# Products of 64 and 32 rows in alternating row groups in a token-mixing and expert kernel

## The chip, the cores and the metric

The kernel runs on one core of one Trainium2 chip. The metric is device microseconds of one execution, and a time is the median of several runs. The core has a matrix engine (TensorE, PE in the rows; its weight loads are listed apart as PEld), a vector engine (VectorE, DVE), an activation engine (ScalarE, ACT), a general one (GpSimd, POOL), and a queue engine (SyncE, SP) that issues transfers. Each works through its own list of instructions in order, and they wait for each other by semaphores.

## The reference

For each of 16 images with 64 channels and 128 x 128 pixels, three layers follow each other. All arithmetic is 32-bit floating point.

```python
# 1. deformable attention: 1024 queries an image, 8 sampled points a query
q_feat = bilinear_sample(feature_map, ref)              # 4 corners a point
off = gelu(layer_norm(q_feat @ W_o1 + b_o1)) @ W_o2 + b_o2
sampled = bilinear_sample(feature_map, ref + off)       # gathered pixels
out = softmax(q . (sampled @ W_k)) applied to (sampled @ W_v)
h = concatenate([out, txt], axis=1)                     # 1024 + 77 tokens
# 2. token mixer, on the normalised tokens
uB = inputs @ B                                         # 64 -> 256 states ("drive")
all_h = scan(a * h + uB);  lds_out = all_h @ C
h = h + sum_i(M_i @ shifted tokens) + lds_out shifted
# 3. six experts, the two best of each token, on the normalised tokens
h1 = relu(x @ expert_w1 + b1);  h2 = relu(h1 @ expert_w2 + b2)
h = h + sum over the chosen two of weight * (h2 @ expert_w3 + b3)
```

## The kernel before

The 1024 queries of an image are 8 tiles of 128; with the text there are 9 tiles of tokens. The work is a software pipeline over images (called batches): in the body of batch b the sampling of batch b goes on together with the mixer of batch b-1, the experts of batch b-2, and the rest of the experts of batch b-3. A body has eight slots, one for each tile of queries. Every engine has its list written out by hand for the eight slots (`before` and `after` for PE and ACT, `slot_chains` for DVE).

Sampling: POOL issues 64 gathers a batch (line 412), eight for each tile, into `G`, which has one place for each tile of a batch. It starts a batch when DVE has written the row numbers `idx` (line 1074), which DVE does in slot 4 of the body of the batch before. PE turns the gathered samples (line 463), ACT moves them out, PE projects them to keys and values (line 475), and DVE computes scores and weighted sums from them. PE may not project the next tile before DVE has read the values (`av_done`).

Tokens are on the free axis in three chunks of 384 for mixer and experts, and channels on the partitions. Three products have a short contraction:

- drive (line 509): `bst`, 64 channels, times `X2`, for two halves of the 256 states. The upper 64 rows of `bst` are zeros, so that all 128 rows are contracted. `X2` holds the tokens in its lower 64 partitions, and the same shifted by one token in its upper 64.
- the experts' first layer (line 575): `w1` for three pairs of experts, times `X3`. The upper half of both is zero.
- gate spreading (line 588): `sel`, a 0/1 matrix for each pair that copies a pair's two gates to 64 partitions each, times the turned gates `gT`, of which six partitions are not zero.

So every product of the kernel uses the whole array of 128 x 128. A product of 384 columns is two instructions in the trace (two passes).

The results of these three, of the experts' second layer (line 579), of the router's first (line 549) and of the experts' last (lines 600 and 602) share `ring`, two PSUM banks used in turn in the order of `RING_USES`. Before a product, `ring_free` waits until the bank's last result has been read, by ACT (lines 809 and 825) or DVE (lines 1207, 1312 and 1322). So the product before the last must have been read when the next one starts.

In the order of PE, a body has these ring products of 64 or 32 live rows: in slot 0 the first layer of chunk 2 (three) and one gate; in slot 1 two gates; in slot 2 one gate; in slot 3 the first layer of chunk 0 and two drives, and later two drives; in slot 4 the first layer of chunk 1, and later two drives; in slot 5 two gates, and later one; in slot 7 two gates.

Of the kernel before, what the change touches and what calls it, by code (L numbers as in the profile page):

```python
# [25 lines left out]
ALU = mybir.AluOpType  # L26
ACT = mybir.ActivationFunctionType
AX = mybir.AxisListType

P = 128  # L30
BATCH, CH, IMG = 16, 64, 128
# [12 lines left out]
EXPERTS = 6  # L44
PAIRS = EXPERTS // 2
ROUTER_H = CH // 2
TOKT = 9
# [47 lines left out]
def bank(*use):  # L95
    return PLACE[use] % 2
# [20 lines left out]
OFFSET_STEPS = 33  # L117
CORNER_STEPS = 4
SHARES = 2
NORM_STEPS = 26  # L120
ROUTE_STEPS = 19

# [6 lines left out]
def build(nc, fm_rows, qcorn, txt, wtab, reftab, ident_in, rank_in, wqo_in, wkv_in, bo1_in, lng_in,  # L129
          lnb_in, wo2_in, bo2_in, a_in, h0_in, bst_in, cst_in, mt_in, rw1_in, rb1_in, rw2_in,  # L130
          w1_in, b1_in, w2_in, b2_in, w3_in, b3_in, sel_in, out):
    with ExitStack() as ctx:
        def sb(name, shape, dt=F32):
            return ctx.enter_context(nc.sbuf_tensor(name, shape, dt))
# [18 lines left out]
        bo2 = sb("bo2", [P, OFFSETS])  # L153
        decay = sb("decay", [P, SHALVES])
        state0 = sb("state0", [P, SHALVES])
        bst = sb("bst", [P, STATES])
        cst = sb("cst", [P, SHALVES, NW])
        mt = sb("mt", [P, TAPS // 2, NW])
        rw1 = sb("rw1", [P, P])
# [5 lines left out]
        b2 = sb("b2", [P, PAIRS])  # L165
        w3 = sb("w3", [P, PAIRS, NW])
        b3 = sb("b3", [P, NW])
        sel = sb("sel", [P, PAIRS, P])

        SAMPLING_CONSTS = [(corner_w, wtab), (wqo, wqo_in), (bo1, bo1_in), (lng, lng_in), (lnb, lnb_in),  # L170
                           (bo2, bo2_in), (ref_pix, reftab), (ident, ident_in), (wo2, wo2_in), (wkv, wkv_in)]
# [47 lines left out]
        X2 = sb("X2", [P, PAD + PADW + 2])  # L219
        states = sb("states", [P, SHALVES, PADW + TAPS])  # L220
        h1 = [sb(f"h1_{k}", [P, TOKT, CH]) for k in range(2)]
        x2n = sb("x2n", [P, TOKT, P])
        X3 = sb("X3", [P, PADW])
        rh = sb("rh", [P, PADW])
        r1 = sb("r1", [P, TOKT, EXPERTS])
# [166 lines left out]
        @block.gpsimd  # L392
        def _(pool):

            nc.gpsimd.memset(H[0][:], 0.0).then_inc(cleared, 1)
            nc.gpsimd.memset(H[1][:], 0.0).then_inc(cleared, 1)
            nc.gpsimd.memset(X2[:], 0.0).then_inc(cleared, 1)
            nc.gpsimd.memset(states[:], 0.0).then_inc(cleared, 1)
            nc.gpsimd.memset(X3[:], 0.0).then_inc(cleared, 1)
            nc.gpsimd.memset(gates[:], 0.0).then_inc(cleared, 1)  # L400
            nc.gpsimd.memset(x2n[:], 0.0).then_inc(cleared, 1)
            nc.gpsimd.memset(batch_row[:], 0.0).then_inc(cleared, 1)

            def body(b, par, nxt, nxt2):
                pool.wait_ge(idx_ready, b + 1)
                for t in range(TILES):

                    if due((b - 1) * TILES + t + 1):
                        pool.wait_ge(t_full, 2 * ((b - 1) * TILES + t + 1))
                    pool.sem_inc(pool_passed, 1)  # L410
                    for k in range(POINTS):
                        nc.gpsimd.indirect_dma_start(  # L412
                            out=G[:, t, k * 4 * CH:(k + 1) * 4 * CH], out_offset=None, in_=fm_rows,
                            in_offset=bass.IndirectOffsetOnAxis(ap=idx[par][:, t * POINTS + k:t * POINTS + k + 1], axis=0),
                        ).then_inc(gather_in[t], 16)

            schedule(pool, lambda: None, body, lambda: None)
# [2 lines left out]
        @block.tensor  # L420
        def _(pe):
            pe.wait_ge(sampling_consts_in, 16 * len(SAMPLING_CONSTS))
            pe.wait_ge(cleared, 8)

            def queries(b, half):

# [75 lines left out]
            def drive(b, s, c):  # L502

                pe.wait_ge(x2_ready, s * CHUNKS + c + 1)
                w = min(CW, SEQ - c * CW)
                for v in range(SHALVES):
                    use = ("drive", c * SHALVES + v)
                    ring_free(b, *use)
                    nc.tensor.matmul(ring[:, bank(*use), 0:w], bst[:, v * P:(v + 1) * P],  # L509
                                     X2[:, PAD + c * CW:PAD + c * CW + w], start=True, stop=True).then_inc(mixer_full, 1)  # L510

            def mix(b, s, c, tiles, nxt, experts):

# [23 lines left out]
            def turn_x3(f, c):  # L537
                pe.wait_ge(x2n_ready, f * TOKT + CT * (c + 1))
                if c > 0:
                    pe.wait_ge(x3_ready, f * CHUNKS + c)  # L540
                for j in range(CT):
                    mm = nc.tensor.transpose(pB[:, j * P:(j + 1) * P], x2n[:, c * CT + j, :], ident[:])
                mm.then_inc(x3_turned, 1)

            def router_hidden(b, f, c):
# [23 lines left out]
            def experts_up(b, f, c, layer, pairs=range(PAIRS)):  # L569

                for m in pairs:
                    use = (f"up{c}", PAIRS * layer + m)
                    ring_free(b, *use)
                    if layer == 0:
                        nc.tensor.matmul(ring[:, bank(*use), 0:CW], w1[:, m, :], X3[:, c * CW:(c + 1) * CW],  # L575
                                         start=True, stop=True).then_inc(full_of(*use), 1)
                    else:
                        pe.wait_ge(read_of(f"up{c}", m), reads(f, f"up{c}", m))
                        nc.tensor.matmul(ring[:, bank(*use), 0:CW], w2[:, m, :], a1[:, m, :],  # L579
                                         start=True, stop=True).then_inc(full_of(*use), 1)  # L580

            def spread_gates(b, f, c, pairs):

                pe.wait_ge(gT_ready, f * CHUNKS + c + 1)
                for m in pairs:
                    use = (f"gate{c}", m)
                    ring_free(b, *use)
                    nc.tensor.matmul(ring[:, bank(*use), 0:CW], sel[:, m, :], gT[:, c * CW:(c + 1) * CW],  # L588
                                     start=True, stop=True).then_inc(full_of(*use), 1)

            def experts_down(b, f, c):
# [146 lines left out]
        @block.scalar  # L738
        def _(act):
            act.wait_ge(sampling_consts_in, 16 * len(SAMPLING_CONSTS))  # L740
            act.wait_ge(cleared, 8)

            def queries_out(b, par):
                for half in range(2):
# [41 lines left out]
            def normalize2(s, par, tiles):  # L786
                act.wait_ge(norm_ready, 2 * s + 2)
                for t in tiles:
                    nc.scalar.activation(x2n[:, t, 0:CH], h1[par][:, t, :], ACT.Identity, bias=nmr[1][:, t:t + 1],
                                         scale=rstd[1][:, t:t + 1]).then_inc(x2n_ready, 1)  # L790

            def move_x2(s, c):
# [4 lines left out]

            def move_x3(f, c):
                act.wait_ge(x3_turned, f * CHUNKS + c + 1)
                nc.scalar.activation(X3[0:CH, c * CW:(c + 1) * CW], pB[0:CH, 0:CW], ACT.Copy).then_inc(x3_ready, 1)  # L800

            def move_gates(f, c):
                act.wait_ge(gates_turned, f * CHUNKS + c + 1)
# [123 lines left out]
        @block.vector  # L927
        def _(dve):
            dve.wait_ge(sampling_consts_in, 16 * len(SAMPLING_CONSTS))
            dve.wait_ge(cleared, 8)  # L930
            V = nc.vector


            V.tensor_scalar(bo2[:], bo2[:], OFFSET_SCALE, None, ALU.mult).then_inc(cleared, 1)
            dve.wait_ge(cleared, 9)
            V.tensor_tensor(ref_pix[:], ref_pix[:], bo2[:].unsqueeze(1).to_broadcast([P, TILES, OFFSETS]),
                            ALU.add).then_inc(cleared, 1)
            dve.wait_ge(cleared, 10)

            hidden_shape = [P, TILES, OFFCH]  # L940

# [278 lines left out]
            def spread(x):  # L1220
                return x[:].unsqueeze(2).to_broadcast(wide)
# [66 lines left out]
            def route_gates(f):  # L1288

                base = f * ROUTE_STEPS  # L1290
                dve.wait_ge(route_exp, 2 * f + 2)
                V.tensor_scalar(t9c[:], t9b[:], 1.0, None, ALU.add).then_inc(route_step, 1)
                yield
                dve.wait_ge(route_step, base + 16)
                V.reciprocal(t9c[:], t9c[:]).then_inc(route_step, 1)
                yield
                V.tensor_tensor(r1[:], top2[:], spread(t9b), ALU.mult).then_inc(route_step, 1)
                yield
                dve.wait_ge(route_step, base + 18)
                V.tensor_tensor(r1[:], r1[:], top1[:], ALU.add).then_inc(route_step, 1)  # L1300
                yield
                dve.wait_ge(route_step, base + 19)
                V.tensor_tensor(gates[:, :, 0:EXPERTS], r1[:], spread(t9c), ALU.mult).then_inc(gates_ready, 1)
                yield

            def gate_units(f, c, pairs):
# [142 lines left out]
def _constants():  # L1449
# [6 lines left out]
    gy, gx = np.meshgrid(_REF_COORD, _REF_COORD, indexing="ij")  # L1456
    pix = np.stack([gx.reshape(-1), gy.reshape(-1)], -1).reshape(TILES, P, 1, 2)
    reftab = np.broadcast_to(pix, (TILES, P, HEADS, 2)).reshape(TILES, P, OFFSETS).transpose(1, 0, 2)
    sel = np.zeros((P, PAIRS, P), np.float32)
    for e in range(EXPERTS):  # L1460
        sel[e, e // 2, (e % 2) * CH:(e % 2 + 1) * CH] = 1.0
    return {
        "wtab": wtab,
        "reftab": np.ascontiguousarray(reftab).astype(np.float32),
# [6 lines left out]
def _layout(x, txt, L0_tok_W_q, L0_tok_W_k, L0_tok_W_v, L0_tok_W_o1, L0_tok_b_o1, L0_tok_ln_g,  # L1471
# [14 lines left out]
    def padded(shape, *parts):  # L1486
        a = np.zeros(shape, np.float32)
        for at, part in parts:
            a[at] = part
        return a  # L1490
# [4 lines left out]
    every = lambda v: np.broadcast_to(v, (P,) + v.shape)  # L1495
    mt = padded((2, CH, TAPS // 2, NW), (s[..., :CH], L0_attn_M.transpose(2, 1, 0).reshape(TAPS // 2, 2, CH, CH).transpose(1, 2, 0, 3)))
    pair = lambda v: v.reshape(PAIRS, P).T
    w1 = padded((P, PAIRS, 2, CH), (s[:CH], L0_ffn_expert_w1.reshape(PAIRS, 2, CH, CH).transpose(2, 0, 1, 3)))
    w2 = padded((2, CH, PAIRS, 2, CH), *[(s[e, :, :, e], L0_ffn_expert_w2[e::2].transpose(1, 0, 2)) for e in range(2)])
    w3 = padded((2, CH, PAIRS, NW), (s[..., :CH], L0_ffn_expert_w3.reshape(PAIRS, 2, CH, CH).transpose(1, 2, 0, 3)))  # L1500
    return {
# [4 lines left out]
        "bo1_in": every(L0_tok_b_o1), "lng_in": every(L0_tok_ln_g), "lnb_in": every(L0_tok_ln_b),  # L1506
        "bo2_in": every(L0_tok_b_o2),
        "a_in": L0_attn_A.reshape(SHALVES, P).T, "h0_in": L0_attn_h0.reshape(SHALVES, P).T,
        "bst_in": padded((P, STATES), (s[:CH], L0_attn_B)),
        "cst_in": padded((P, SHALVES, NW), (s[..., :CH], L0_attn_C.reshape(SHALVES, P, CH).transpose(1, 0, 2))),  # L1510
        "mt_in": mt.reshape(P, TAPS // 2, NW),
        "rw1_in": padded((P, P), (s[:CH, :ROUTER_H], L0_ffn_router_w1)),
# [23 lines left out]
```

## Time and profile before

| | |
|---|---|
| median of 3 runs | 1609.45 us (1608.92 to 1614.27) |
| profiled execution, its own time | 1606.34 us |
| its span, first to last instruction | 1604.5 us |
| mean granted TensorE clock | 0.974 |
| PE, DVE, POOL, ACT busy | 89%, 76%, 66%, 46% |

A row of the chain view has start, length and what; one of the timeline has start, length, engine, line, operation, result<-operands, shape, count, and in brackets the idle time ahead of it with what ended it. Times of matmuls reach to the modelled end of the last pass in the pipeline, so that neighbours overlap on paper: the distance from start to start is what the array took.

### The profile page before, as it was taken

The numbers are of one execution on the slowest core, as the hardware profiler recorded it, in microseconds if no ns is written. First come the engines' busy times: TensorE is split into PE (matmuls) and PEld (weight loads), VectorE is DVE, ScalarE is ACT, GpSimd is POOL, SyncE is SP. The second block draws the span as 40 slices with busy tenths as digits, with TensorE's granted clock in tenths as the row PEclk, the third lists the DMA queues.
The fourth block names the chain that finished last, engine by engine and source line by source line (L and its number), as shares of the span: only waits on it lengthen the run. The fifth ranks groups of instructions, "written<-read, shape, count | busy, mean of one in ns | idle before, by whom it ended". The sixth has DMA issues, their size and how long they took to land.

```text
span 1604.5 us, 30809 instructions
## 1 busy us (share of the span) xinstructions
PE 1424.4 (89%) x9696; PEld 1177.9 (73%) x9696; DVE 1216.6 (76%) x3810; ACT 731.8 (46%) x1937; POOL 1058.3 (66%) x1036
## 2 busy tenths in 40 slices
PE   2465688999999999999999999999999999999897
PEld 1455676878878787878778787878778786877564
DVE  3276878878888878888798878878798878877422
ACT  0213335464544536454544536354544536463532
POOL 2777777776767777676767777776767777770000
PEclk9877799999999999999999999999999999999999
DMA  4343434334343334333333334343333333330000
GB/s 128 101 128 99 128 100 129 99 105 123 100 124 103 121 98 133 88 109 118 103 118 102 118 102 132 86 112 114 103 118 102 121 100 103 96 110 17 6 7 8
DMA packets 75343, 160.82 MB, mean 100 GB/s; under 512 B 38688, under 2 KB 40224, under 8 KB 72992
## 3 DMA queue, kind: packets, MB, share of 16 engines
q0 software_dynamic: 49152, 134.28, 28.6%
q1 hardware_dynamic: 26016, 24.39, 5.0%
q8 instruction: 88, 1.44, 0.4%
q14 instruction: 87, 0.71, 0.1%
HBM read 154.09 MB, written 4.51 MB: 99 GB/s over the span
## 4 chain that ended last, share of the span: by engine, by line
PE 48%; POOL 21%; issue 14%; DVE 12%; ACT 2%; DMA 1%; DVEq 0%; SPq 0%; POOLq 0%; ACTq 0%
POOL G L412 21%; PE kv L475 8%; PE tbank L463 6%; PE ring L588 5%; PE ring L579 4%; PE ring L600 4%; PE pA L438 3%; PE pA L530 3%; PE ring L575 2%; PE ring L549 2%; PE pB L530 2%; PE pB L557 2%; DVE av L1136 2%; DVE states L1207 1%; PE ring L509 1%
## 5 line engine op out<-in xcount | busy, mean ns | idle before, releaser
L412 POOL DMA_INDIRECT G<-in_fm_rows,idx x1024 | 1050.9, 1026 | 389.2 <-issue 306.2
L475 PE MATMUL kv<-wkv,sT 128*128 128x128 f32 x2048 | 278.3, 293 | 80.6 <-DVE prodv L1129 71.7
L475 PEld LDWEIGHTS kv<-wkv,sT 128*128 128x128 f32 x2048 | 261.1, 206 | 106.7 <-DVE prodv L1129 91.6
L1105 DVE TENSOR_TENSOR G<-G,w 128x1024 f32<-128x1024 f32 (+1 forms) x256 | 269.3, 1052 | 45.5 <-DMA G<-in_fm_rows,idx 45.5
L463 PE MATMUL tbank<-ident,G 128*128 128x128 f32 x2048 | 253.3, 279 | 17.4 <-ACT G L771 17.4
L463 PEld LDWEIGHTS tbank<-ident,G 128*128 128x128 f32 x2048 | 238.6, 146 | 30.9 <-ACT G L771 17.7
L771 ACT ACTIVATE G<-G,w 128x64 f32<-128x64 f32 x640 | 161.1, 335 | 193.6 <-DMA G<-in_fm_rows,idx 193.5
L825 ACT ACTIVATE a<-ring,b 128x384 f32<-128x384 f32 x288 | 165.9, 579 | 147.6 <-PE ring L579 101.9
L762 ACT ACTIVATE sT<-tbank 128x512 f32<-128x512 f32 x256 | 146.1, 589 | 131.5 <-PE tbank L463 130.6
L1312 DVE TENSOR_TENSOR a<-ring,a 128x384 f32<-128x384 f32 x144 | 79.3, 553 | 101.7 <-PE ring L588 101.3
L575 PE MATMUL ring<-X,w 128*128 128x384 f32 x288 | 115.0, 512 | 22.0 <-DVE fin L1322 8.1
L1136 DVE TENSOR_REDUCE av<-prodv 128x64 f32<-128x512 f32 x128 | 131.8, 1029 | 0.0
L600 PE MATMUL ring<-w,a 128*128 128x96 f32 x864 | 120.7, 276 | 5.4 <-DVE a L1312 5.4
L530 PEld LDWEIGHTS pA<-mt,X 128*128 128x128 f32 x960 | 117.3, 192 | 7.5 <-issue 0.7
L1129 DVE TENSOR_TENSOR prodv<-kv,probs 128x512 f32<-128x512 f32 x128 | 87.5, 684 | 45.7 <-ACT probs L777 45.0
L530 PE MATMUL pA<-mt,X 128*128 128x96 f32 x960 | 121.2, 273 | 0.5 <-DVE states L1207 0.5
L588 PE MATMUL ring<-gT,sel 128*128 128x384 f32 x288 | 119.3, 507 | 1.6 <-ACT a L825 0.8
L579 PE MATMUL ring<-a,w 128*128 128x384 f32 x288 | 113.1, 502 | 6.0 <-DVE states L1207 5.0
L600 PEld LDWEIGHTS ring<-w,a 128*128 128x128 f32 x864 | 108.0, 192 | 9.6 <-DVE a L1312 4.9
L1111 DVE TENSOR_TENSOR prodk<-kv,qo 128x512 f32<-128x512 f32 x128 | 87.2, 682 | 36.5 <-PE kv L475 24.6
L575 PEld LDWEIGHTS ring<-X,w 128*128 128x128 f32 x288 | 45.4, 189 | 69.7 <-ACT a L825 27.1
L1115 DVE TENSOR_REDUCE scores<-prodk 128x64 f32<-128x512 f32 x128 | 86.9, 679 | 0.9
(133 smaller groups left out, 1986.6 us busy)
## 6 DMA issues: line engine op xcount, KB each, us to landing
qc<-in_qcorn SPq DMA_DIRECT2D x16, 1024.0 KB, 5.4
G<-in_fm_rows,idx POOLq DMA_INDIRECT x1024
out<-fin SPq DMA_DIRECT2D x32, 96.0 KB
corner_w<-in_wtab SPq DMA_DIRECT2D x1, 1024.0 KB, 6.9
out<-fin SPq DMA_DIRECT2D x16, 64.0 KB
w<-in_w_in SPq DMA_DIRECT2D x2, 192.0 KB, 2.6
H<-in_txt SPq DMA_DIRECT2D x16, 19.2 KB
out<-fin SPq DMA_DIRECT2D x16, 19.2 KB
```

The source lines that it names most:

```text
L412: nc.gpsimd.indirect_dma_start(out=G[:, t, k * 4 * CH:(k + 1) * 4 * CH], out_offset=None, in_=fm_rows, in_offset=bass.IndirectOffsetOnAxis ...
L463: mm = nc.tensor.matmul(tbank[:, half, j, :], G[:, t, at:at + 2 * CH], ident[:], is_transpose=True, start=(x == 0), stop=(x == 1))
L475: mm = nc.tensor.matmul(kv[:, k, :], sT[t % 2][:, k, :], wkv[:], start=True, stop=True)
L530: nc.tensor.matmul(dst, X2[:, at:at + P], mt[:, i, :], start=(i == 0), stop=False)
L575: nc.tensor.matmul(ring[:, bank(*use), 0:CW], w1[:, m, :], X3[:, c * CW:(c + 1) * CW], start=True, stop=True).then_inc(full_of(*use), 1)
L579: nc.tensor.matmul(ring[:, bank(*use), 0:CW], w2[:, m, :], a1[:, m, :], start=True, stop=True).then_inc(full_of(*use), 1)
L588: nc.tensor.matmul(ring[:, bank(*use), 0:CW], sel[:, m, :], gT[:, c * CW:(c + 1) * CW], start=True, stop=True).then_inc(full_of(*use), 1)
L600: nc.tensor.matmul(dst, a3[:, m, j * P:(j + 1) * P], w3[:, m, :], start=(m == 0), stop=False)
L771: op = nc.scalar.activation(at, at, ACT.Copy, scale=w4[par][:, t, j:j + 1])
L825: nc.scalar.activation(dst[:, m, :], ring[:, bank(*use), 0:CW], ACT.Relu, bias=bias[:, m:m + 1]).then_inc(read_of(*use), 1)
L1105: V.tensor_tensor(view, view, w4[par][:, t, at:to].unsqueeze(2).to_broadcast([P, to - at, CH]), ALU.mult).then_inc(g_weighted, 1)
L1136: V.tensor_reduce(av[:], prodv[:].rearrange("p k c -> p c k"), AX.X, ALU.add).then_inc(avsum_done, 1)
```

## The change

Drive, first layer and gate spreading contract only the rows that are live, and neighbours use different rows. Drive contracts 64 rows: the first half of the states partitions 0 to 63, the second half partitions 64 to 127, where `X2` has the tokens shifted by one, so its columns start one later. The first layer contracts 64 rows, pair 0 in the lower half, pair 1 in the upper, pair 2 in the lower; for this the normalised tokens `x2n` are written twice, side by side, and `X3` is moved out on all 128 partitions. Gate spreading contracts 32 rows, the pair m in rows 32 m to 32 m + 31, for which the gates are written three times. The two clearings of `X3` and `x2n` at the start fall away, `sel` shrinks to a third and `bst` to a half. No instruction changes its place on an engine, and the ring and all waits stay as they were.

```diff
@@ drive
-                    nc.tensor.matmul(ring[:, bank(*use), 0:w], bst[:, v * P:(v + 1) * P],
-                                     X2[:, PAD + c * CW:PAD + c * CW + w], start=True, stop=True).then_inc(mixer_full, 1)
+                    rows, at = slice(v * CH, (v + 1) * CH), PAD + c * CW + v
+                    nc.tensor.matmul(ring[:, bank(*use), 0:w], bst[rows, :], X2[rows, at:at + w],
+                                     start=True, stop=True).then_inc(mixer_full, 1)
@@ experts_up
-                        nc.tensor.matmul(ring[:, bank(*use), 0:CW], w1[:, m, :], X3[:, c * CW:(c + 1) * CW],
+                        rows = slice(m % 2 * CH, (m % 2 + 1) * CH)
+                        nc.tensor.matmul(ring[:, bank(*use), 0:CW], w1[rows, m, :], X3[rows, c * CW:(c + 1) * CW],
@@ spread_gates
-                    nc.tensor.matmul(ring[:, bank(*use), 0:CW], sel[:, m, :], gT[:, c * CW:(c + 1) * CW],
+                    rows = slice(m * STRIP, (m + 1) * STRIP)
+                    nc.tensor.matmul(ring[:, bank(*use), 0:CW], sel[rows, :], gT[rows, c * CW:(c + 1) * CW],
@@ normalize2 (ACT)
-                    nc.scalar.activation(x2n[:, t, 0:CH], h1[par][:, t, :], ACT.Identity, bias=nmr[1][:, t:t + 1],
+                    src = h1[par][:, t, :].unsqueeze(1).to_broadcast([P, 2, CH])
+                    nc.scalar.activation(x2n[:, t], src, ACT.Identity, bias=nmr[1][:, t:t + 1],
@@ move_x3 (ACT)
-                nc.scalar.activation(X3[0:CH, c * CW:(c + 1) * CW], pB[0:CH, 0:CW], ACT.Copy).then_inc(x3_ready, 1)
+                nc.scalar.activation(X3[:, c * CW:(c + 1) * CW], pB[:, 0:CW], ACT.Copy).then_inc(x3_ready, 1)
@@ route_gates (DVE)
-                V.tensor_tensor(gates[:, :, 0:EXPERTS], r1[:], spread(t9c), ALU.mult).then_inc(gates_ready, 1)
+                strips = [P, TOKT, PAIRS, EXPERTS]
+                copies = gates[:].rearrange("p t (m e) -> p t m e", e=STRIP)[:, :, 0:PAIRS, 0:EXPERTS]
+                V.tensor_tensor(copies, r1[:].unsqueeze(2).to_broadcast(strips),
+                                t9c[:].unsqueeze(2).unsqueeze(3).to_broadcast(strips), ALU.mult).then_inc(gates_ready, 1)
@@ start of POOL
-            nc.gpsimd.memset(X3[:], 0.0).then_inc(cleared, 1)
-            nc.gpsimd.memset(x2n[:], 0.0).then_inc(cleared, 1)
```

## Rows read from the trace of the kernel before

**Rows 1.** The page: busy time, granted clock by slices, shares of the chain.

```profile
PE 1424.4 (89%) x9696; PEld 1177.9 (73%) x9696; DVE 1216.6 (76%) x3810; ACT 731.8 (46%) x1937; POOL 1058.3 (66%) x1036
...
PEclk9877799999999999999999999999999999999999
...
PE 48%; POOL 21%; issue 14%; DVE 12%; ACT 2%; DMA 1%; DVEq 0%; SPq 0%; POOLq 0%; ACTq 0%
```

**Rows 2.** The chain that ended last, from 800 to 960 us.

```profile
916.00 1.06 POOL G L412
...
947.07 2.64 DMA G<-in_fm_rows,idx
...
956.26 1.76 PE pA L438 x16
```

**Rows 3.** Waits (total us, times, longest), and one line's instructions.

```profile
POOL G L412 <- DVE idx L1074: 81.2, 13, 28.1
...
L1074 DVE TENSOR_SCALAR idx<-rowf,batch_row x16: 241/248/255, 34.7 to 1364.1; 128x64 uint32<-128x64 f32 x16
```

**Rows 4.** Stretches: length, then PE, PEld, DVE, ACT, POOL busy, PEclk, DMA.

```profile
100.00:200.00 100.00, 60.48 (x356) 56.19 (x357) 71.74 (x189) 31.84 (x98) 76.85 (x77) 0.78 0.37 110
200.00:300.00 100.00, 84.02 (x600) 74.19 (x600) 84.04 (x261) 42.24 (x123) 76.84 (x77) 0.95 0.37 112
...
400.00:500.00 100.00, 97.20 (x691) 81.26 (x691) 85.34 (x274) 50.35 (x134) 74.47 (x73) 1.00 0.37 109
```

**Rows 5.** Timeline of PE from 860 to 955 us.

```profile
861.93 2.40 PE L575 MATMUL ring<-X,w 128*128 128x384 f32 x6
864.16 0.87 PE L588 MATMUL ring<-gT,sel 128*128 128x384 f32 x2
864.87 1.92 PE L438 MATMUL pA<-wqo,qc 128*128 128x96 f32 x16
...
882.40 1.75 PE L588 MATMUL ring<-gT,sel 128*128 128x384 f32 x4
883.98 1.91 PE L463 MATMUL tbank<-ident,G 128*128 128x128 f32 x16
...
896.29 0.81 PE L575 MATMUL ring<-X,w 128*128 128x384 f32 x2
897.78 1.56 PE L575 MATMUL ring<-X,w 128*128 128x384 f32 x4 [0.68 <-DVE fin L1322]
...
915.44 1.29 PE L509 MATMUL ring<-X,bst 128*128 128x333 f32 x4
916.57 1.25 PE L530 MATMUL pA<-mt,X 128*128 128x96 f32 x10
...
922.04 1.46 PE L588 MATMUL ring<-gT,sel 128*128 128x384 f32 x4
923.33 1.95 PE L475 MATMUL kv<-wkv,sT 128*128 128x128 f32 x16
...
952.81 1.55 PE L575 MATMUL ring<-X,w 128*128 128x384 f32 x4 [1.96 <-DVE a L1312]
```

**Rows 6.** Timeline of PE, 904.17 to 904.30 us: one pass that had waited.

```profile
904.17 0.59 PE L579 MATMUL ring<-a,w 128*128 128x384 f32 x1 [0.33 <-DVE states L1207]
```

**Rows 7.** Instructions of the tile ring: ns min/median/max, first and last start.

```profile
L588 PE MATMUL ring<-gT,sel x288: 485/487/848, 295.1 to 1597.2; 128*128 128x384 f32 x144
```

**Rows 8.** Groups by line and shape: busy, mean ns, idle before.

```profile
L783 ACT ACTIVATE x1n<-H,nmr,rstd 128x128 f32<-128x128 f32 x144 | 60.2, 482 | 5.3 <-DVE nmr L1195 4.9
...
L789 ACT ACTIVATE x2n<-h,nmr,rstd 128x64 f32<-128x64 f32 x144 | 50.9, 428 | 3.6 <-DVE nmr L1195 3.3
...
L1303 DVE TENSOR_TENSOR gates<-r,t9c 128x54 f32<-128x54 f32 x16 | 3.5, 216 | 0.1
```

**Rows 9.** Timeline of the first 40 us.

```profile
10.39 0.17 DVE L934 TENSOR_SCALAR bo<-bo 128x16 f32<-128x16 f32 x1 [10.39 <-DMA wkv<-in_wkv_in]
```

**Rows 10.** Stretches of the end: columns as in rows 4.

```profile
1520.00:1604.50 84.50, 71.38 (x379) 47.29 (x378) 21.21 (x81) 25.04 (x50) 0.00 (x0) 0.97 0.03 7
```

More of the change, by code:

```diff
@@ L119 @@
 SHARES = 2
+STRIP = 32
 NORM_STEPS = 26
@@ L155, in build @@
         state0 = sb("state0", [P, SHALVES])
-        bst = sb("bst", [P, STATES])
+        bst = sb("bst", [P, P])
         cst = sb("cst", [P, SHALVES, NW])
@@ L167, in build @@
         b3 = sb("b3", [P, NW])
-        sel = sb("sel", [P, PAIRS, P])
+        sel = sb("sel", [P, P])
         SAMPLING_CONSTS = [(corner_w, wtab), (wqo, wqo_in), (bo1, bo1_in), (lng, lng_in), (lnb, lnb_in),
@@ L221, in build @@
         h1 = [sb(f"h1_{k}", [P, TOKT, CH]) for k in range(2)]
-        x2n = sb("x2n", [P, TOKT, P])
+        x2n = sb("x2n", [P, TOKT, 2, CH])
         X3 = sb("X3", [P, PADW])
@@ L422, in _ @@
             pe.wait_ge(sampling_consts_in, 16 * len(SAMPLING_CONSTS))
-            pe.wait_ge(cleared, 8)
+            pe.wait_ge(cleared, 6)
             def queries(b, half):
@@ L541, in turn_x3 @@
                 for j in range(CT):
-                    mm = nc.tensor.transpose(pB[:, j * P:(j + 1) * P], x2n[:, c * CT + j, :], ident[:])
+                    mm = nc.tensor.transpose(pB[:, j * P:(j + 1) * P], x2n[:, c * CT + j].rearrange("p a c -> p (a c)"), ident[:])
                 mm.then_inc(x3_turned, 1)
@@ L740, in _ @@
             act.wait_ge(sampling_consts_in, 16 * len(SAMPLING_CONSTS))
-            act.wait_ge(cleared, 8)
+            act.wait_ge(cleared, 6)
             def queries_out(b, par):
@@ L929, in _ @@
             dve.wait_ge(sampling_consts_in, 16 * len(SAMPLING_CONSTS))
-            dve.wait_ge(cleared, 8)
+            dve.wait_ge(cleared, 6)
             V = nc.vector
             V.tensor_scalar(bo2[:], bo2[:], OFFSET_SCALE, None, ALU.mult).then_inc(cleared, 1)
-            dve.wait_ge(cleared, 9)
+            dve.wait_ge(cleared, 7)
             V.tensor_tensor(ref_pix[:], ref_pix[:], bo2[:].unsqueeze(1).to_broadcast([P, TILES, OFFSETS]),
                             ALU.add).then_inc(cleared, 1)
-            dve.wait_ge(cleared, 10)
+            dve.wait_ge(cleared, 8)
             hidden_shape = [P, TILES, OFFCH]
@@ L1458, in _constants @@
     reftab = np.broadcast_to(pix, (TILES, P, HEADS, 2)).reshape(TILES, P, OFFSETS).transpose(1, 0, 2)
-    sel = np.zeros((P, PAIRS, P), np.float32)
+    sel = np.zeros((P, P), np.float32)
     for e in range(EXPERTS):
-        sel[e, e // 2, (e % 2) * CH:(e % 2 + 1) * CH] = 1.0
+        sel[e // 2 * STRIP + e, (e % 2) * CH:(e % 2 + 1) * CH] = 1.0
     return {
@@ L1497, in _layout @@
     pair = lambda v: v.reshape(PAIRS, P).T
-    w1 = padded((P, PAIRS, 2, CH), (s[:CH], L0_ffn_expert_w1.reshape(PAIRS, 2, CH, CH).transpose(2, 0, 1, 3)))
+    w1 = padded((2, CH, PAIRS, 2, CH), *[(s[m % 2, :, m], L0_ffn_expert_w1[2 * m:2 * m + 2].transpose(1, 0, 2)) for m in range(PAIRS)])
     w2 = padded((2, CH, PAIRS, 2, CH), *[(s[e, :, :, e], L0_ffn_expert_w2[e::2].transpose(1, 0, 2)) for e in range(2)])
@@ L1508, in _layout @@
         "a_in": L0_attn_A.reshape(SHALVES, P).T, "h0_in": L0_attn_h0.reshape(SHALVES, P).T,
-        "bst_in": padded((P, STATES), (s[:CH], L0_attn_B)),
+        "bst_in": L0_attn_B.reshape(CH, SHALVES, P).transpose(1, 0, 2).reshape(P, P),
         "cst_in": padded((P, SHALVES, NW), (s[..., :CH], L0_attn_C.reshape(SHALVES, P, CH).transpose(1, 0, 2))),
```

## The prediction

> **What bounds the kernel now.** I read the page first, then the chain, the waits, and the timeline of PE. PE is the busiest engine with 89%, and the chain lies on it for 48% of the span, on POOL for 21% [rows 1]. A batch takes (1364.1 - 34.7) / 15 = 88.6 us from one `idx` to the next [rows 3]. Once all stages run, PE is busy 97 of 100 us at the full clock, 2.4 GHz [rows 4]. POOL waits for `idx` 81.2 us; without the longest wait, 28.1 us at the start, that is 53 us in 12 waits, 4.4 us a batch [rows 3]. So POOL is not the floor by itself: it could take a batch 4.4 us faster, but `idx` comes late, and it comes late because DVE's slot 4 follows PE's slots 0 to 3. The chain shows the loop: POOL's gathers from 916.00 on, a landing at 947.07, then PE from 956.26 on [rows 2] until the next `idx`. What PE loses or wins in slots 0 to 3 (some 54 of 89 us) moves `idx`, and with it the batch. In the other part, slots 4 to 7, POOL and PE run side by side. At 952.81 PE had waited 1.96 us for DVE, but 91 us earlier, at 861.93, the same place had no wait [rows 5]: there PE carried its lateness through. I count slots 4 to 7 for half of the batches.
>
> **What a product costs, and where the ring holds it.** Two gates, four passes, took 923.33 - 922.04 = 1.29 us, 0.32 us a pass, 0.64 a product [rows 5]. If two products in different rows ran side by side, I expect the second's first pass beside the first's second pass, since each product's own two passes share rows: 0.32 us saved of 1.29, or some 0.2 if the second's weight load (0.10 us, below) falls into it. But the second product also needs the other bank of the ring, and that bank's reader is often the slower. The two gates of slot 1 took 883.98 - 882.40 = 1.58 us, 0.29 more than two products without a wait: the second waits for ACT's reading. Three first-layer products took 864.16 - 861.93 = 2.23 instead of 1.93: the third waits until the first has been read, which no overlap makes earlier. In slot 3 the second waited until 897.78 for DVE [rows 5]. Of the pairs, the two drives at 915.44 (1.13 us for 333 columns) and the two gates at 922.04 ran without a wait [rows 5]. Both are in slots 4 and 5. So the overlap brings 2 x 0.2 = 0.4 us a batch, outside the stretch that always counts.
>
> **What a change of the row count costs.** The trace has no product of fewer than 128 rows, so this is bounded. Going through PE's order, a body now changes between 128, 64 and 32 rows 21 times: two for each of ten places, and one more in slot 0, from 64 to 32. At the low end a change costs nothing: behind the gates at 922.04 the next line's first pass follows after exactly 4 x 0.32 us [rows 5], its weights having been loaded while the gates streamed. Below nothing it can't go, as passes and loads stay as many and as wide. At the high end the array runs empty before the next weights load. A pass whose load was not ahead lasts 0.59 us [rows 6] against 0.487 in the median [rows 7]: 0.10 us of load. Of the 0.487 only 0.32 is streaming, the other 0.165 runs out behind the last column. Together 0.27 us. I take 0.19 us, the load and half of the run-out: the nearest row is the exposed load [rows 6], where the array stood empty already, and a run-out of part of the rows may be shorter.
> A page of the Trainium skill speaks against the change here: TensorEngine Tiling (Array Packing), Tiling Modes, says that changing the tiling mode drains the engine, while a change of tile within a mode does not. No row of this trace can show it, as all tiles are 128*128. By that rule a change would lie at 0.10 to 0.27 us and not at nothing.
>
> **Where the changes fall.** Slots 0 to 3 hold 11 of them. Seven are covered: the entry of slot 0 (or by the wait at 952.81), the first layer's entry at 896.29, since its second product waits for DVE anyway until 897.78, the gates at 882.40, whose second product waits 0.29 us for its bank, both ends of the gate in slot 2 and the end of the first drives, where PE waits for ACT or DVE next, and the end of the second drives, on which `idx` no longer hangs. Open are four: from the first layer to the gate at 864.16, the ends at 864.87 and 883.98, where PE goes on without a gap [rows 5], and the entry of the second pair of drives. 4 x 0.19 = 0.76 us. Slots 4 to 7 hold 10, nine of them with no wait beside them: 9 x 0.19 - 0.4 = 1.3 us, in half of the batches 0.65. Sum: 1.4 us a batch. All stages run for 13 batches: 18 us. Behind the last gather PE is busy 71 of 84.5 us [rows 10] and the ring's waits stand at most places; I take a dozen open changes, 12 x 0.19 = 2.3 us, less 3 pairs of 0.2: some 2 us.
>
> **The other edits.** ACT writes the tokens twice: by line 783, of the same width, 482 against 428 ns [rows 8], 9 x 0.054 = 0.5 us a batch on an engine that is 46% busy [rows 1]. It is covered by PE's work of slots 0 and 1; without cover it would be 0.5 x 13 = 6 us, which the range holds. Moving `X3` on 128 partitions has the same free size: nothing. The gates' threefold write has 162 elements instead of 54, 216 ns now [rows 8]; at worst it triples, 0.43 us more a batch, but it comes behind `idx` and ahead of slot 5's work on PE, and I take nothing. The two clearings at the start lie in front of a wait for DMA until 10.39 us [rows 9], and the smaller loads come behind it: nothing.
>
> **The sum** is 18 + 2 = 20 us on the profiled execution, 1606.3 + 20 = 1626.3; the median of the runs is 3.1 us above that execution, so 1629.5, rounded 1630 (+1.3%). With 0.10 us a change: (0.4 + 0.25) x 13 + 1 = some 9 us, 1619. With 0.27: (1.08 + 1.0) x 13 + 3 = 30 us, 1640.
>
> **Rivals.** *The changes are free and the ring holds the overlap back.* Then only the two open pairs win, 0.4 us in half of 13 batches, 2.6 us: 1607, no change that can be measured (about 0.3%, 4.8 us). For it: weights of the next line are loaded ahead everywhere today. Against it: they can be, because all tiles are alike. This is also the case in which the row groups don't overlap at all.
> *Faster: the products overlap, and at more places than the open pairs.* Neighbours in different rows run together and free PE earlier behind each pair; it decides if a change costs under 0.02 us. The two open pairs in all 13 batches give 2 x 0.32 x 13 = 8 us, 1601; if the waits of 0.29 us at the ring's second products shrink too, by 0.3 us at two more places in slots 0 to 3, another 8 us, 1593. POOL's 4.4 us a batch [rows 3] would allow it. Against it: those waits hang on readers that follow the first product, which comes no earlier.
> The Trainium skill's page TensorE: Matmul & The Clock Gate, Part 3, says that matmuls in different row groups run concurrently, four of 32 rows being measured at 3.07 times the speed. No row here shows such a pair.
> *Slower still: the clock falls.* From 100 to 200 us, with PE busy for 60 us, the granted clock was 0.78, a mean of its levels 1.2 and 2.4 GHz; from 200 to 300 us, with 84 us, it was 0.95; with 97 us it is 1.00 [rows 4]. If the gaps at the changes and the half-used array bring it back to 0.95 in the middle, PE's 54 us on the path lose 5%, 2.7 us a batch, 35 us beside the 20: 1665. Against it: PE stays busier than it was there.
>
> **How the numbers follow.** Forecast 0.52; free changes 0.25; faster 0.10; clock 0.13. Slower by over 0.3%: 0.52 + 0.13 and a little of the second case, 0.67; same 0.22; faster 0.11. The range goes from 1603, which takes in the second case and half of the third, to 1655, which takes in 0.27 us a change with the uncovered 6 us of ACT, and half of the clock's case.
>
> **What would show it.** In the profile after: gaps of 0.1 to 0.27 us in PE's starts where the tile's rows change, at 864.16, 864.87 and 883.98 of a batch; the pairs at 915.44 and 922.04 shorter than 1.13 and 1.29 us by 0.2; the three first-layer products still at 2.2 us; POOL's wait for `idx` grown from 53 us by some 15; the clock at 1.00 from 300 us on. No gaps would make the forecast wrong, and so would a first layer of three in clearly under 1.9 us, or a clock under 1.00.

## The result: 1689 us, 4.7% slower

The changed kernel takes 1689.35 us (median of four, 1685.38 to 1692.81) where the kernel before took 1610.83 beside it: a ratio of 1.047 (95% interval 1.045 to 1.049). The forecast was 1630 us. The sign was right, and 59 us are missing. The profiled execution has 1692.81 us, its span 1691.0.

The page after, the lines of rows 1:

```profile
PE 1487.3 (88%) x9696; PEld 1199.2 (71%) x9696; DVE 1218.0 (72%) x3810; ACT 738.1 (44%) x1937; POOL 1081.2 (64%) x1034
...
PEclk9977799999999999999899989999899999999887
...
PE 39%; POOL 26%; issue 16%; DVE 12%; ACT 4%; DMA 2%; DVEq 0%; SPq 0%; POOLq 0%; ACTq 0%
```

DVE and ACT are busy for as long as before. PE is busy 63 us longer, though it does the same passes, and its clock is no longer full: eights stand in the middle of the run and at its end, where only nines stood. The mean clock fell from 0.974 to 0.937. The chain moved from PE (48% to 39%) to POOL (21% to 26%).

The waits and the `idx` line, as in rows 3:

```profile
POOL G L411 <- DVE idx L1077: 123.8, 14, 29.8
...
L1077 DVE TENSOR_SCALAR idx<-rowf,batch_row x16: 242/246/254, 34.5 to 1427.5; 128x64 uint32<-128x64 f32 x16
```

A batch takes (1427.5 - 34.5) / 15 = 92.9 us instead of 88.6, 64 us in all, and the end behind the last `idx` takes 1691.0 - 1427.5 = 263.5 us instead of 240.4, another 23. POOL now waits (123.8 - 29.8) / 13 = 7.2 us a batch for `idx`.

Three batches after, each from one `idx` to the next (columns as in rows 4), and the same three before:

```profile
388.20:478.60 90.40, 86.32 (x607) 69.59 (x607) 75.32 (x240) 45.75 (x121) 67.30 (x64) 1.00 0.38 109
478.60:573.30 94.70, 89.48 (x607) 72.23 (x607) 75.15 (x239) 45.96 (x121) 68.01 (x64) 0.96 0.36 104
763.80:863.00 99.20, 91.59 (x607) 73.22 (x607) 75.07 (x239) 46.07 (x121) 68.70 (x64) 0.93 0.35 100
```

```profile
376.40:465.20 88.80, 86.01 (x607) 71.48 (x607) 75.00 (x239) 45.71 (x121) 65.69 (x64) 1.00 0.38 111
465.20:554.00 88.80, 86.10 (x607) 71.45 (x607) 75.23 (x240) 45.76 (x121) 65.67 (x64) 1.00 0.38 111
734.00:824.80 90.80, 86.23 (x606) 71.56 (x606) 74.70 (x239) 45.56 (x121) 65.42 (x64) 1.00 0.37 109
```

The batch whose clock stayed at 1.00 is 1.6 us longer than before. The one at 0.96 is 5.9 us longer, the one at 0.93 8.4 us. So a batch at full clock costs about what the forecast gave it, 1.4 us, and the rest comes with the clock. Over the whole span, the mean clocks say that PE was denied (1 - 0.937) x 1691.0 - (1 - 0.974) x 1604.5 = 65 us more of full clock than before, of the 86 us that the span grew. This is the most that the clock can have cost, as PE may also have waited at the low level.

What the changes of the row count and the pairs cost, from the timeline of PE after:

```profile
864.97 0.83 PE L509 MATMUL ring<-X,bst 64*128 64x333 f32 x4
865.73 1.35 PE L530 MATMUL pA<-mt,X 128*128 128x96 f32 x10
...
870.98 0.49 PE L566 MATMUL pB<-ident,gates 128*128 128x128 f32 x3
871.40 0.91 PE L590 MATMUL ring<-gT,sel 32*128 32x384 f32 x4
872.24 2.05 PE L474 MATMUL kv<-wkv,sT 128*128 128x128 f32 x16
...
898.23 1.97 PE L462 MATMUL tbank<-ident,G 128*128 128x128 f32 x16
900.12 0.92 PE L576 MATMUL ring<-X,w 64*128 64x384 f32 x4
903.63 0.91 PE L576 MATMUL ring<-X,w 64*128 64x384 f32 x2 [2.60 <-ACT a L828]
904.47 0.91 PE L590 MATMUL ring<-gT,sel 32*128 32x384 f32 x2
```

Three transposes take 3 x 0.11 us from 870.98, so the array was free at 871.30. The weights load of the gates starts at 871.40 and their first pass 0.10 us later: a gap of 0.2 us. The two gates, four passes, then take 0.65 us, and the next line's load starts only at 872.24, again 0.10 us behind the last column. The whole place took 872.34 - 871.30 = 1.04 us, against 1.29 before [rows 5]. So a change of the row count costs 0.2 us, and a pair that the ring lets through runs in half the time. In slot 0 (900.12) the pair ran side by side as well, and then PE waited 2.60 us for ACT, where the ring holds the third product back. ACT itself was late: it read the bank only after it had moved gathered samples, and for these it had waited 2.80 us for a gather to land.

```profile
900.14 2.02 ACT L773 ACTIVATE G<-G,w 128x64 f32<-128x64 f32 x8 [2.80 <-DMA G<-in_fm_rows,idx]
902.06 1.05 ACT L764 ACTIVATE sT<-tbank 128x512 f32<-128x512 f32 x2
903.01 1.03 ACT L828 ACTIVATE a<-ring,b 128x384 f32<-128x384 f32 x2
```

So PE's wait in slot 0 hangs on the gathers, and these on `idx`, which comes behind PE's slots 0 to 3. A low clock behind that wait lies on this loop.

### The profile page after: what moved, and what is told of

The parts are those of the page before. It is cut to its first block, busy times and chain, and to the rows that moved or that the text cites. A ratio compares the mean times of both kernels' runs of the same rounds, so it can differ in the third digit from the quotient of the medians.

```text
span 1691.0 us, 30807 instructions
## 1 busy us (share of the span) xinstructions
PE 1487.3 (88%) x9696; PEld 1199.2 (71%) x9696; DVE 1218.0 (72%) x3810; ACT 738.1 (44%) x1937; POOL 1081.2 (64%) x1034
## 4 chain that ended last, share of the span: by engine, by line
PE 39%; POOL 26%; issue 16%; DVE 12%; ACT 4%; DMA 2%; DVEq 0%; SPq 0%; POOLq 0%; ACTq 0%
POOL G L411 26%; PE kv L474 7%; PE ring L590 4%; PE tbank L462 4%; PE pA L437 4%; PE ring L602 4%; PE ring L580 3%; PE ring L576 2%; DMA G<-in_fm_rows,idx 2%; PE ring L549 2%; PE pB L557 2%; DVE av L1139 2%; PE pA L530 1%; DVE states L1210 1%; PE ring L509 1%
## 5 line engine op out<-in xcount | busy, mean ns | idle before, releaser
L411 POOL DMA_INDIRECT G<-in_fm_rows,idx x1024 | 1075.8, 1051 | 431.7 <-issue 306.0
L474 PE MATMUL kv<-wkv,sT 128*128 128x128 f32 x2048 | 292.1, 302 | 77.7 <-DVE prodv L1132 68.7
L474 PEld LDWEIGHTS kv<-wkv,sT 128*128 128x128 f32 x2048 | 272.7, 214 | 108.1 <-DVE prodv L1132 96.2
L576 PE MATMUL ring<-X,w 64*128 64x384 f32 x288 | 107.8, 559 | 45.2 <-ACT a L828 28.9
L602 PE MATMUL ring<-w,a 128*128 128x96 f32 x864 | 131.1, 292 | 5.9 <-DVE a L1318 5.4
L602 PEld LDWEIGHTS ring<-w,a 128*128 128x128 f32 x864 | 117.9, 207 | 13.0 <-DVE a L1318 8.2
L530 PE MATMUL pA<-mt,X 128*128 128x96 f32 x960 | 126.8, 280 | 0.0
L590 PE MATMUL ring<-gT,sel 32*128 32x384 f32 x288 | 116.6, 559 | 1.7 <-DVE a L1318 1.0
L576 PEld LDWEIGHTS ring<-X,w 64*128 64x128 f32 x288 | 39.0, 190 | 91.4 <-ACT a L828 52.6
L437 PEld LDWEIGHTS pA<-wqo,qc 128*128 128x128 f32 x512 | 79.2, 244 | 25.1 <-issue 23.0
```

The lines of the kernel that those rows point to most:

```text
L411: nc.gpsimd.indirect_dma_start(out=G[:, t, k * 4 * CH:(k + 1) * 4 * CH], out_offset=None, in_=fm_rows, in_offset=bass.IndirectOffsetOnAxis ...
L474: mm = nc.tensor.matmul(kv[:, k, :], sT[t % 2][:, k, :], wkv[:], start=True, stop=True)
L530: nc.tensor.matmul(dst, X2[:, at:at + P], mt[:, i, :], start=(i == 0), stop=False)
L576: nc.tensor.matmul(ring[:, bank(*use), 0:CW], w1[rows, m, :], X3[rows, c * CW:(c + 1) * CW], start=True, stop=True).then_inc(full_of(*use), 1)
L590: nc.tensor.matmul(ring[:, bank(*use), 0:CW], sel[rows, :], gT[rows, c * CW:(c + 1) * CW], start=True, stop=True).then_inc(full_of(*use), 1)
L602: nc.tensor.matmul(dst, a3[:, m, j * P:(j + 1) * P], w3[:, m, :], start=(m == 0), stop=False)
```

## Experiments

Each ratio is against the kernel before on the same chip, with its 95% interval. "Middle" is the stretch from 300 to 1400 us of the profiled execution.

**Short rows without overlap and without copies**

```diff
-bst[:, v * P:(v + 1) * P],  X2[:, PAD + c * CW:PAD + c * CW + w]
+bst[0:CH, v * P:(v + 1) * P],  X2[0:CH, PAD + c * CW:PAD + c * CW + w]
-w1[:, m, :], X3[:, c * CW:(c + 1) * CW]
+w1[0:CH, m, :], X3[0:CH, c * CW:(c + 1) * CW]
-sel[:, m, :], gT[:, c * CW:(c + 1) * CW]
+sel[0:32, m, :], gT[0:32, c * CW:(c + 1) * CW]
```

> The kernel before with the three products cut to 64 or 32 rows, but always rows 0 to 63 or 0 to 31: as many changes of the row count as in the change, no two products that could overlap, no copies. Theory A (each change of the row count leaves a gap of 0.195 us; the later idx lengthens PE's wait in slot 0, where the clock then falls): about as slow as the change, 1680 to 1700 us, mean clock 0.93 to 0.95. Rival B (the copies on ACT and DVE, or the alternating rows themselves, make the loss): 1625 to 1640 at most, clock near 0.97.

1695.15 us, 1.051 (1.047 to 1.054). The short rows alone make the loss; the 0.3% between this kernel and the change lie within the two intervals, so what the overlap gives back and the copies cost together can't be told from nothing here.

**Full rows, but the array runs empty at the ten places' ends**

PE waits for its own last product, in `drive` behind the second of the two, in `experts_up` behind chunk 1, and in the same way in `spread_gates`:

```diff
+                pe.wait_ge(mixer_full, fulls(s, *use))
...
+                if layer == 0 and c == 1:
+                    pe.wait_ge(full_of(*use), fulls(f, *use))
```

> The kernel before with full 128-row products, but PE waits for its own last product at the ends of the ten groups, so that the array runs empty there without any change of the row count. Theory A (gaps, then a longer wait, then the clock): gaps of 0.25 to 0.4 us at ten places instead of 0.195 at 21, so 1630 to 1690 us, and the clock falls in the middle of the run too, under 0.99 from 300 to 1500 us. Rival C (the clock falls because half the array's rows lie idle): clock 1.00 in the middle, and at most 1640 us.

1640.12 us, 1.018 (1.016 to 1.021). Here are the middles of this kernel and of the one with short rows, one line each:

```profile
300.00:1400.00 1100.00, 1049.80 (x7263) 850.51 (x7262) 898.34 (x2852) 547.93 (x1451) 799.00 (x768) 1.00 0.36 107
```

```profile
300.00:1400.00 1100.00, 1068.14 (x7081) 854.72 (x7081) 872.83 (x2776) 531.32 (x1407) 782.46 (x748) 0.97 0.35 104
```

The first has full rows and 50 us of idle time on PE, and the clock held. The second has short rows and 32 us of idle time, and the clock fell. A gap of the first kernel, 942.30 + 0.10 - 940.78 - 1.29 = 0.33 us behind two gates, is larger than one of a change of the row count, 0.2 us; but it has ten of them a batch, and the other 21:

```profile
940.78 1.46 PE L591 MATMUL ring<-gT,sel 128*128 128x384 f32 x4
942.30 2.05 PE L475 MATMUL kv<-wkv,sT 128*128 128x128 f32 x16
```

So ten such gaps alone cost 31 us and leave the clock at 1.00. The sharpest pair of stretches is this: ten microseconds of the drained kernel with its long wait in slot 0, where the clock held, and of the kernel with short rows, where the profile shows no wait of PE, with what came behind each.

```profile
967.30:977.30 10.00, 7.17 (x37) 4.51 (x37) 7.35 (x21) 5.02 (x15) 7.61 (x8) 1.00 0.38 109
977.30:987.30 10.00, 10.00 (x86) 9.61 (x86) 6.98 (x34) 4.54 (x12) 7.65 (x8) 1.00 0.43 116
```

```profile
1364.40:1374.40 10.00, 9.97 (x51) 6.14 (x50) 8.72 (x36) 6.62 (x17) 7.87 (x8) 1.00 0.34 100
1374.40:1377.80 3.40, 3.40 (x18) 3.40 (x18) 2.91 (x20) 0.38 (x1) 2.49 (x4) 0.50 0.37 94
```

PE busy for 7.17 of 10 us with full rows kept 2.4 GHz; PE busy for 9.97 of 10 us, with the short gates and first layer of slots 7 and 0 in it, went to 1.2 GHz. So it was not idle time that brought this fall. With a wait behind all 24 products:

> The kernel before with full 128-row products, PE waiting for its own product after each of the 24 drives, first-layer products and gates of a batch, not only at the ten ends: more idle time on PE than the changed kernel has at its changes of the row count. Theory C (idle rows next to waits pull the clock down, gaps alone don't): the clock stays at 0.99 or more from 300 to 1400 us, and the time is what the gaps cost, 1650 to 1690 us. Theory A (gaps and longer waits do it): clock under 0.97 there and 1700 us or more.

1693.15 us, 1.048 (1.042 to 1.054), middle clock 0.98. Neither expectation held in full: enough idle time (59 us in the middle) brings the clock down without any short row, but here it cost as much time as the change with half the loss of clock. One of its falls, with the stretch ahead:

```profile
793.50:803.50 10.00, 7.40 (x43) 5.25 (x42) 6.80 (x31) 4.84 (x13) 7.56 (x9) 1.00 0.35 101
803.50:817.20 13.70, 12.78 (x40) 8.40 (x39) 5.52 (x27) 2.33 (x5) 10.34 (x12) 0.50 0.34 104
```

With full rows, 7.40 of 10 us busy were followed by a fall here and 7.17 by none above, so that the busy share does not settle it for full rows either.

**The copies alone** (only the diffs of `normalize2`, `move_x3` and `route_gates`)

> The kernel before with tokens written twice, X3 moved on 128 partitions and gates written three times; products unchanged with 128 rows. Theory A: 1605 to 1615 us, clock 0.97. Rival B (ACT's and DVE's longer writes lie on the path): 1630 us or more.

1617.90 us, 1.005 (1.003 to 1.007), clock 1.00 in the middle: some 8 us (5 to 11 by the interval) for what the prediction took as covered. In which place is not shown.

**One of the three at a time** (each with the copies it needs)

> The kernel before with drive alone in 64 rows, six changes of the row count in slots 3 and 4, no copies. Switch gaps alone: three of them on the path, less the overlap: 1610 to 1620 us. Theory C: PE does not wait long in slots 3 and 4, so the clock stays at 1.00 in the middle.

> The kernel before with the first layer alone in 64 rows (with the doubled tokens), drive and gates in 128: six changes of the row count a batch. Switch gaps alone: some 0.6 us a batch on the path, 1620 us. Theory C: the three products of slot 0 stand beside the wait, so the clock falls in some batches there: 1625 to 1655 us, clock below 0.97.

> The kernel before with gate spreading alone in 32 rows (gates written three times): twelve changes of the row count a batch. With drive alone at +3 us, the first layer alone at +19 and the change at +78: gaps alone say some 0.8 us a batch, 1622 us. Theory C: gates stand in slots 7 and 0 at the wait, so the clock falls there: 1630 to 1660 us.

Drive 1612.03 us, 1.002 (1.001 to 1.004); first layer 1628.04, 1.012 (1.008 to 1.015); gates 1648.18, 1.023 (1.019 to 1.026). The middle's clock is 1.00, 0.98 and 0.99, the last in a profiled execution of 1637.47 us. The three sum to 3.7% where the change has 4.7%. Drive, which stands far from PE's long wait, costs next to nothing.

**Only slot 0, and all but slot 0**

The first is the kernel before with all the copies and with short rows in slot 0 only; the second is the changed kernel with the two choices the other way round.

```diff
+rows = slice(m % 2 * CH, (m % 2 + 1) * CH) if c == 2 else slice(0, P)
+rows = slice(m * 32, (m + 1) * 32) if (c, m) == (1, 2) else slice(0, P)
```

> The kernel before with only the four ring products of slot 0 short (three of 64 rows, one of 32; the copies are made), three changes of the row count a batch. Gaps alone: some 0.3 us a batch, with the copies 1615 to 1622 us, clock 1.00 in the middle. Theory C: the clock falls there in several batches, 1625 to 1645 us.

> The changed kernel, but the three first-layer products and the gate of slot 0 contract all 128 rows again (the other rows of the weights are zero); no work is added, three changes of the row count of 21 fall away and no others. Theory C: the clock stays at 1.00 in the middle, 1635 to 1660 us. Theory A: three gaps less, some 0.4 us a batch, 1680 us, and the clock falls in slot 0 as before.

Slot 0 alone costs 1644.69 us, 1.020 (1.017 to 1.024), with three changes of the row count a batch. Three gaps of 0.2 us in 13 batches would be 8 us and the copies another 8, of the 32 us that it lost. Taking those changes out of the changed kernel gives 1653.75 us, 1.028 (1.025 to 1.031): the loss against the kernel before beside it falls from 79 to 45 us, 34 us back for four products. The timeline of PE at slot 0 of the slot-0 kernel, and its stretches ahead of and behind the fall:

```profile
505.57 1.91 PE L463 MATMUL tbank<-ident,G 128*128 128x128 f32 x16
507.41 0.92 PE L576 MATMUL ring<-X,w 64*128 64x384 f32 x4
508.99 0.91 PE L576 MATMUL ring<-X,w 64*128 64x384 f32 x2 [0.67 <-ACT a L828]
509.83 0.91 PE L590 MATMUL ring<-gT,sel 32*128 32x384 f32 x2
510.67 2.71 PE L438 MATMUL pA<-wqo,qc 128*128 128x96 f32 x16
```

```profile
501.00:511.00 10.00, 9.31 (x52) 5.98 (x51) 8.86 (x36) 6.50 (x17) 7.65 (x8) 1.00 0.34 97
511.80:515.20 3.40, 3.40 (x18) 3.40 (x18) 2.23 (x19) 0.44 (x1) 2.63 (x3) 0.50 0.38 116
```

And the same slot before the change, around its longest kind of wait (1.96 us, rows 5):

```profile
944.50:954.50 10.00, 7.87 (x44) 5.33 (x42) 6.92 (x29) 5.12 (x14) 7.56 (x8) 1.00 0.39 111
954.50:958.00 3.50, 3.29 (x22) 2.76 (x22) 3.25 (x12) 1.35 (x4) 2.82 (x3) 1.00 0.39 105
```

PE busy for 7.87 of 10 us with full rows: the clock stays at 2.4 GHz. PE busy for 9.31 of 10 us, with short rows in it: the clock goes to 1.2. Busy time as the profile counts it does not tell the two apart; in these stretches the rows do.

The two gates of slot 7 put back on full rows as well:

> The changed kernel with the products next to PE's wait at the turn of the body, the two gates of slot 7 and all four of slot 0, back on 128 rows; slots 1 to 5 short. Theory C: clock 0.99 or more from 300 to 1400 us, 1635 to 1648 us. If the clock falls as often as with slot 0 alone put back (1654 us, 37 us of low clock after 300 us), short rows elsewhere are enough.

1665.56 us, 1.031 (1.028 to 1.035), no better than with slot 0 alone. The expectation was too narrow: in the batch shown here the fall comes in slot 3, where three first-layer products and two drives, all short, stand around two waits.

```profile
550.07 1.10 PE L576 MATMUL ring<-X,w 64*128 64x384 f32 x4 [0.47 <-DVE fin L1328]
551.65 2.12 PE L509 MATMUL ring<-X,bst 64*128 64x384 f32 x4 [0.48 <-ACT a L828]
553.69 3.78 PE L474 MATMUL kv<-wkv,sT 128*128 128x128 f32 x16
```

The projection behind it takes 3.78 us instead of 2.

**Work put into slot 0's wait**

```diff
+if c == 2 and layer == 0 and m == 2:
+    for _ in range(10):
+        nc.tensor.matmul(pB[:, CW:512], ident[0:CH, :], ident[0:CH, :], start=True, stop=True)
```

> The changed kernel with ten products of 64 rows and 128 columns, whose result nobody reads, put in PE's wait ahead of the third first-layer product of slot 0 (2.1 us at full clock). Theory A: the clock stays at 1.00 through most of 300 to 1500 us, and the time falls to 1635 to 1665 us, though work was added. Rival C (idle rows pull the clock down): clock still under 0.98 there, time 1685 us or more.

> The changed kernel with ten products in PE's wait of slot 0 again, this time of 128 rows (same 128 columns, result read by nobody; two more changes of the row count). The 64-row filling left the clock falling there. Theory C (the clock falls because the array's rows lie idle in slot 0): clock 1.00 through most of 300 to 1500 us, 1640 to 1670 us. Theory A (the length of the wait alone, or the gaps): no better than with the 64-row filling, clock under 0.98 there, 1690 us or more.

With 64 rows 1698.97 us, 1.052 (1.048 to 1.057), middle clock 0.96 as in the change; with 128 rows (`ident[:]`) 1691.78 us, 1.053 (1.048 to 1.057), middle clock 0.98. Filling the wait with short rows does nothing for the clock; full rows halve the low clock, but the time that was expected of it did not come. That their own 2.1 us and two more changes use up what the clock brings is likely, but not shown.

**The end alone on full rows**

Only behind the loop over batches do the first layer, as here, and the gates in the same way contract all rows; drive stays short.

```diff
-rows = slice(m % 2 * CH, (m % 2 + 1) * CH)
+rows = slice(m % 2 * CH, (m % 2 + 1) * CH) if not (isinstance(b, int) and b >= BATCH) else slice(0, P)
```

> The changed kernel, but in the three bodies behind the last gather the first layer and the gates contract 128 rows again (drive stays short); until then nothing is changed. In the changed kernel the clock lies low for 53 us there, 23 us of it lost beside before, and the end is 23 us longer. If the clock makes the end's loss: 1665 to 1672 us, and low clock behind 1500 us for 15 us at most. If the end's loss is in gaps: 1680 us or more.

1670.12 us, 1.037 (1.034 to 1.040). The end behind the last `idx` takes 1669.9 - 1426.5 = 243.4 us, so 20 of its 23 us are back. The end from 1500 us on, first in the change, then here:

```profile
1500.00:1691.00 191.00, 170.81 (x859) 120.56 (x858) 73.95 (x259) 62.44 (x136) 10.38 (x11) 0.87 0.05 13
```

```profile
1500.00:1669.00 169.00, 150.48 (x854) 104.23 (x852) 73.01 (x256) 62.57 (x136) 9.67 (x10) 0.97 0.06 14
```

**Only the two pairs that the ring lets through** (drives of slot 4, two gates of slot 5; the drives' second weights lie beside the first in `bst`, and the gates are written three times)

> The kernel before with short rows only at the two pairs that the ring does not hold back: the drives of slot 4 and the two gates of slot 5 (gates written three times; tokens once). In the changed kernel such a pair took 0.65 instead of 1.29 us, so with two gaps of 0.195 us each place wins 0.25 us, 0.5 us a batch: 1603 to 1609 us, clock 1.00 in the middle, and the one version that could beat before. If short rows anywhere bring the clock down, or the gates' copies cost: 1612 us or more.

1623.49 us, 1.008 (1.006 to 1.011): slower than before, though each place got shorter. The timeline of PE in slot 0 of that kernel shows where the gain went, in full rows all through:

```profile
957.87 1.91 PE L463 MATMUL tbank<-ident,G 128*128 128x128 f32 x16
961.41 1.55 PE L577 MATMUL ring<-X,w 128*128 128x384 f32 x4 [1.63 <-DVE a L1318]
965.43 1.65 PE L577 MATMUL ring<-X,w 128*128 128x384 f32 x2 [2.47 <-ACT a L828]
966.87 1.49 PE L591 MATMUL ring<-gT,sel 128*128 128x384 f32 x2
```

PE comes to slot 0 earlier, waits there 1.63 and 2.47 us for DVE and ACT, and behind that the passes at 965.43 run at half the clock (0.50 from 965.0 to 968.4 us). Before, the two waits were 1.96 us [rows 5] and 0.35 us, and the clock held.

```profile
954.71 0.91 PE L575 MATMUL ring<-X,w 128*128 128x384 f32 x2 [0.35 <-ACT a L825]
```

No version beat the kernel before.

## Why the prediction was wrong

*What bounds the kernel.* Borne out: the loop of `idx`, POOL's gathers and PE's slots 0 to 3 is there after too, with PE's lateness now in POOL's wait, which grew by 41 us where the prediction had some 15.

*A change of the row count at 0.19 us.* Borne out: 0.2 us, the exposed load and a part of the run-out. By the rows that it rests on this was an estimate between 0 and 0.27, and half of the run-out was a choice, so the second digit is luck. The Trainium skill (TensorEngine Tiling (Array Packing), Tiling Modes) says that a change of the tiling mode drains the engine, while a change of tile within a mode does not. The trace after agrees, with a gap of 0.2 us at 871.30 and none between the two gates behind it.

*The overlap at 0.2 of 1.29 us a pair.* Mis-sized: the first passes of both products start together and the second passes as well, so a free pair takes 0.65 us, 0.64 saved. The Trainium skill (TensorE: Matmul & The Clock Gate, Part 3) says that matmuls in different row groups run concurrently. The trace after agrees, with these 0.65 us. That the overlap gains nothing where the ring holds the next product was right: the two first-layer products at 900.12 also overlap, and the third waits for ACT all the same. But that wait had grown, from 0.35 us at 954.71 before to 2.60 us here, and the three products with it to 904.47 - 900.12 = 4.35 us, where the prediction expected 2.2.

*Where the changes fall, 1.4 us a batch.* The batches with a full clock give 1.6 and, at the last one, (1427.5 - 1337.3) - (1364.1 - 1274.4) = 0.5 us. This term held, in part by luck: with 0.64 instead of 0.2 us saved at each of two pairs, in half of the batches, it would have been 1.0 us, and the copies, which it did not hold, add some 8 / 13 = 0.6 us.

*The copies at nothing.* Mis-sized: 8 us by the kernel that has them alone. The 6 us that the range held for them lie within its interval.

*The clock.* This is the step that failed. The sum took it at nothing; I gave its fall 13 in 100 and argued against it that PE stays busier than in the stretches where the clock had been low [rows 4]. PE did stay as busy, and the clock fell all the same: the low level came after stretches with short rows in them, at PE busy shares at which full rows kept it up (9.97 of 10 us against 7.17). It is worth up to 65 of the 86 us by which the span grew; the other 22 are about the forecast's 20. Its price as a rival was short as well. I took 5% of PE's 54 us in slots 0 to 3; measured are 4 and 7% of the clock in whole batches, and the end, which I had left out of that rival, lost 23 us, of which 20 came back with full rows there and a clock of 0.97 instead of 0.87 from 1500 us on.

What stays open: how much of the clock's fall is due to rows and how much to the longer wait in slot 0 in each single batch. Shown is that either can do it: the kernel with 24 drains fell with full rows only, the kernels with short rows with PE busy for 9.31 and 9.97 of 10 us. That it is the rows, and not the changes between row counts themselves, is read from the two fillings, as the one with full rows has two changes more and half the low clock; no run takes the two further apart. That the free pairs' fall comes from the waits alone is read from its timeline, where the rows around it are full; no run took those waits away.

## What to carry to other kernels

Rows that contract zeros can be worth their place: here they kept one tile shape, so that weights loaded ahead, and they kept the clock. Before cutting products to fewer rows, count the changes of shape at the 0.2 us measured here against the pairs whose output banks are both free, and look where the shortened work makes PE wait next. Where PE stands close to a wait for another engine, give a fall of the clock the chance and the price of a main case.

## What the hardware showed that I had not expected

Two products in different row groups ran completely side by side, both passes of each, 0.65 us for what took 1.29. A kernel that saved some 0.2 us at each of two places ahead of a wait had the clock at 1.2 GHz behind that wait and was 0.8% slower; its threefold gates, which may account for a part, are in the kernel with the copies alone too, whose clock was 1.00. And products of 64 rows, put into an idle stretch, filled PE's busy time there but left the clock as low as the idle time had (0.96 in the middle with and without them).
